# Weight chunks fetched in pairs, with rows of 8 KB, from the thirteenth chunk on

### What does this kernel compute?

```python
xn = layernorm(x)
q2 = (xn @ wq.T + bq) @ wiq.T + biq          # same for k2 and v2
k2 = (xn @ wk.T + bk) @ wik.T + bik
v2 = (xn @ wv.T + bv) @ wiv.T + biv
mask[src, dst] = softplus(edge_type_weights)[edge_type - 1]   # -inf elsewhere
attn = softmax(q2_heads @ k2_heads.T / 8 + mask)              # 16 heads of 64
x = x + (attn @ v2_heads) @ wo.T + bo
x_int = clip(round(layernorm(x) / scale), -127, 127)
out = x + (x_int * scale) @ (ternary_weight - 1).T + bias
```

### What was edited?

The host lays the weights out so that a row of one partition holds two neighbouring chunks, 8 KB, for all chunks. Chunks 0 to 11 are still fetched one by one, each as the half of such rows. From chunk 12 on one transfer brings chunks g and g + 1 into two neighbouring slots, and adds to the semaphore of the first of them alone; whoever wants either chunk waits for that one. Up to chunk 33 a pair is issued when chunk g - 6 is used up; from 34 on when the pair three ahead has landed and the old chunks of both slots are used up.

```diff
+PAIRS_FROM = 12
 LEAD = 6
 FOLLOW_TO = 34
-IN_FLIGHT = 5
+IN_FLIGHT = 6
...
+        def landing(g):
+            first = g if g < PAIRS_FROM else g - g % 2
+            return landed[first % SLOTS], 16 * (first // SLOTS + 1)
...
-            for g in range(PROJ + T):
+            def weights(g, count):
+                w, first = (w_proj, 0) if g < PROJ else (w_ternary, PROJ)
+                rows = slots[:, g % SLOTS:g % SLOTS + count, :]
+                return rows if g < PROJ else rows.bitcast(I32), w[(g - first) // 2, :, g % 2:g % 2 + count, :]
+
+            for g in range(PAIRS_FROM):
                 if g == 3:
                     sp.dma_start(const_sb[:], const).then_inc(s_const, 16)
-                if LEAD <= g < FOLLOW_TO:
+                if g >= LEAD:
                     sp.wait_ge(chunk_done, g - LEAD + 1)
-                if g >= FOLLOW_TO:
-                    sp.wait_ge(landed[(g - IN_FLIGHT) % SLOTS], 16 * ((g - IN_FLIGHT) // SLOTS + 1))
-                    sp.wait_ge(chunk_done, g - SLOTS + 1)
-                if g < PROJ:
-                    sp.dma_start(slots[:, g % SLOTS, :], w_proj[g // T, g % T]).then_inc(landed[g % SLOTS], 16)
+                sp.dma_start(*weights(g, 1)).then_inc(landed[g], 16)
+            for g in range(PAIRS_FROM, PROJ + T, 2):
+                if g < FOLLOW_TO:
+                    sp.wait_ge(chunk_done, g - LEAD + 1)
                 else:
-                    sp.dma_start(slots[:, g % SLOTS, :].bitcast(I32),
-                                 w_ternary[g - PROJ]).then_inc(landed[g % SLOTS], 16)
+                    sp.wait_ge(*landing(g - IN_FLIGHT))
+                    sp.wait_ge(chunk_done, g + 1 - SLOTS + 1)
+                sp.dma_start(*weights(g, 2)).then_inc(landed[g % SLOTS], 16)
...
             def weights_landed(g):
-                pe.wait_ge(landed[g % SLOTS], 16 * (g // SLOTS + 1))
+                pe.wait_ge(*landing(g))
...
     def chunks(w):
-        return np.asarray(w).reshape(T, P, T, P).transpose(0, 3, 2, 1).reshape(T, P, F)
+        return np.asarray(w).reshape(T // 2, 2, P, T, P).transpose(0, 4, 1, 3, 2).reshape(T // 2, P, 2, F)
```

More of the change, by code:

```diff
@@ L323, in _ @@
                 tree = w_tree[:, i]
-                pool.wait_ge(landed[g % SLOTS], 16 * (g // SLOTS + 1))
+                pool.wait_ge(*landing(g))
                 columns = slots[:, g % SLOTS, :].rearrange("p (k o) -> p k o", k=T)
@@ L416, in convert @@
                 g = PROJ + j
-                act.wait_ge(landed[g % SLOTS], 16 * (g // SLOTS + 1))
+                act.wait_ge(*landing(g))
                 nc.scalar.activation(w_bf[:, j, :], slots[:, g % SLOTS, :].bitcast(I32), ACT.Copy,
@@ L777, in sum_weights @@
                 g = WO + j
-                dve.wait_ge(landed[g % SLOTS], 16 * (g // SLOTS + 1))
+                dve.wait_ge(*landing(g))
                 nc.vector.tensor_reduce(w_sum[:, j, :], slots[:, g % SLOTS, :].rearrange("p (k o) -> p k o", k=T), AX.X,
@@ L914 @@
         "in_edges": np.ascontiguousarray(np.concatenate([edge_columns(a) for a in (src, dst, edge_type_5)], axis=1)),
-        "in_w_proj": np.stack([chunks(w) for w in (L0_gnn_wq, L0_gnn_wiq, L0_gnn_wk, L0_gnn_wik, L0_gnn_wv,
+        "in_w_proj": np.concatenate([chunks(w) for w in (L0_gnn_wq, L0_gnn_wiq, L0_gnn_wk, L0_gnn_wik, L0_gnn_wv,
                                                    L0_gnn_wiv, L0_gnn_wo)]),
```

### What did one profiled run look like?

The page is one execution under the profiler, slowest core; times in us unless marked ns, Lnnn a source line. Parts: engine busy times, 40 slices in busy tenths (PEclk is TensorE's granted clock), DMA queues, the critical chain, the costliest instruction groups (busy, mean ns, idle before and its releaser), DMA issues.

```text
span 105.7 us, 4780 instructions
## 1 busy us (share of the span) xinstructions
PE 98.1 (93%) x2110; PEld 90.7 (86%) x2110; DVE 54.5 (52%) x149; ACT 39.4 (37%) x118; POOL 33.7 (32%) x51
## 2 busy tenths in 40 slices
PE   6799989999999999999969998799999999999970
PEld 3279989999999999999949998798998899898870
DVE  0365750799525692881006960001575779386931
ACT  1340851621624426122212577455231644052420
POOL 4015055031403930000000033304999932992100
PEclk9999999999999999999999999999999999999998
DMA  2999999998999999999999999999999999300004
GB/s 72 380 408 412 409 411 406 397 350 307 322 357 402 358 353 397 391 324 338 363 415 422 403 411 406 411 405 412 409 400 409 409 411 402 158 0 6 0 0 149
DMA packets 10243, 34.87 MB, mean 330 GB/s; under 512 B 1392, under 2 KB 2032, under 8 KB 10224
## 3 DMA queue, kind: packets, MB, share of 16 engines
q1 hardware_dynamic: 9792, 34.31, 83.6%
q10 hardware_dynamic: 432, 0.27, 1.0%
HBM read 34.18 MB, written 0.39 MB: 327 GB/s over the span
## 4 chain that ended last, share of the span: by engine, by line
PE 79%; DMA 10%; DVE 4%; issue 3%; ACT 1%; DVEq 1%
PE proj_ps L455 62%; DMA slots<-in_w_proj 7%; PE mid L455 4%; DMA x_t<-in_x_turned 3%; PE mid L528 2%; PE mid L502 2%; PE mid L493 2%; PE mid L511 2%; PE mid L623 1%; PE turn_ps L518 1%; PE turn_ps L455 1%; DVE z L865 1%; PE turn_ps L589 1%; PE turn_ps L444 1%; DVE stat L857 1%
## 5 line engine op out<-in xcount | busy, mean ns | idle before, releaser
L455 PE MATMUL proj_ps<-act_t,slots 128*64 128x96 f32 x768 | 33.8, 247 | 0.2 <-issue 0.2
L455 PEld LDWEIGHTS proj_ps<-act_t,slots 128*64 128x64 f32 x768 | 32.4, 137 | 1.0 <-issue 0.6
L455 PE MATMUL proj_ps<-xn_t,slots 128*64 128x96 f32 x512 | 23.1, 247 | 2.0 <-issue 2.0
L455 PEld LDWEIGHTS proj_ps<-xn_t,slots 128*64 128x64 f32 x512 | 21.6, 137 | 2.8 <-issue 2.3
L317 POOL TENSOR_TENSOR att<-att,rsm 96x384 f32<-96x384 f32 x4 | 3.3, 823 | 31.3 <-DVE rsm L766 31.3
L691 DVE COPY_PREDICATED winner<-att 96x384 f32<-96x384 uint32 x12 | 9.8, 816 | 5.6 <-ACT att L367 4.7
L359 ACT ACTIVATE act_t<-proj_ps,small_sb 128x96 f32<-128x96 f32 x16 | 5.4, 340 | 15.2 <-PE proj_ps L455 15.2
L359 ACT ACTIVATE qk<-proj_ps,small_sb 128x96 f32<-128x96 f32 x16 | 5.4, 340 | 14.8 <-PE proj_ps L455 14.8
L298 POOL TENSOR_TENSOR src_hot<-src_is,vote_w 128x576 bf16<-128x576 bf16 x4 | 4.8, 1212 | 18.3 <-DVE src_is L681 18.3
L334 POOL TENSOR_SCALAR w_bf<-slots 128x1024 bf16<-128x1024 int32 x6 | 6.1, 1043 | 3.7 <-DVE weighted L823 3.7
L755 DVE SCALAR_TENSOR_TENSOR att<-mid,mask 96x384 f32<-96x384 f32 x4 | 2.2, 549 | 8.5 <-PE mid L502 8.4
(11 more groups left out here) (130 smaller groups left out, 132.3 us busy)
## 6 DMA issues: line engine op xcount, KB each, us to landing
slots<-in_w_proj SPq DMA_DIRECT2D x56, 512.0 KB, 6.3
slots<-in_w_ternary SPq DMA_DIRECT2D x8, 512.0 KB, 6.3
out<-res SPq DMA_DIRECT2D x2, 192.0 KB, 1.9
x_t<-in_x_turned ACTq DMA_DIRECT2D x1, 192.0 KB, 3.4
x_t<-in_x_turned SPq DMA_DIRECT2D x1, 192.0 KB, 3.2
const_sb<-in_const SPq DMA_DIRECT2D x1, 160.5 KB, 6.1
edges_sb<-in_edges ACTq DMA_DIRECT2D x1, 36.0 KB, 5.8
small_sb<-in_small ACTq DMA_DIRECT2D x1, 34.5 KB, 4.5
```

The costliest lines, as they stand in the source:

```text
L455: mm = nc.tensor.matmul(bank[c:c + D, :], slots[:, g % SLOTS, k * P + c:k * P + c + D], operand[:, k, :], start=(k == 0), stop=(k == T - 1))
```

### What were the times without the change?

| | before |
|---|---|
| time, median of 3 runs | 107.95 us (106.54 to 108.81) |
| time of the profiled execution | 107.92 us |
| its span | 105.7 us |
| TensorE busy | 98.1 us (93%) |
| VectorE, ScalarE, GpSimd busy | 54.5, 39.4, 33.7 us |
| weight transfers | 64 of 512 KB |
| read from HBM | 34.18 MB, 327 GB/s over the span |
| TensorE's share of the chain that ended last | 79%, DMA 10%, DVE 4% |

### What was predicted before the run?

From 15.14 us on TensorE was taken to set the end, with the removed transfers off its path. The sum 107.95 - 0 + 0 to 0.5 was given as 107.9 us, range 106.3 to 109.6 us.

### What happened to the run time?

The kernel now needs 2.9% more time.

The changed kernel takes 110.39 us, the median of 4 runs (109.98 to 110.82); the kernel before took 108.38 us in the same rounds (106.54 to 109.2, 4 runs). The ratio is 1.0294, 95% interval [1.0157, 1.043]: slower, by more than the noise; whether by more than 2% the interval leaves open. The profiled execution of the changed kernel took 110.58 us and has a span of 108.5 us, 2.8 us more than the 105.7 us before. In the whole text a median is taken over all runs, while a ratio leaves out runs over 1.5% above the quickest of the same kernel.

A forecast was written before the change was run, and what follows sets the result against it.

The forecast's parts named there:

- no change as the likeliest case: Whole kernel: time within 2% of before, chance 0.79; faster by over 2% 0.09, slower by over 2% 0.12.
- The two pauses of TensorE without a releaser: In the streaming part, 1.05 and 0.91 us before; claimed to stretch a little or not, adding 0 to 0.5 us.
- the stretch from 25 to 39 us: Streaming at 352 GB/s with TensorE busy for all 14.00 us; claimed that SyncE waits for TensorE, not TensorE for weights.
- larger packets: Claimed as what may stretch the two pauses in the streaming part a little, or not; 0 to 0.5 us in the sum.
- The change begins six chunks behind the last wait for weights: TensorE's last chain piece waiting for weights precedes the seventh chunk, 7.01 us; removed transfers and waits lie off this path, gain 0.
- A pair lands in 5.6 us: Up to pair 32/33: 4.3 + 1.28 us to land, 6.75 us until needed, some 1.2 us to spare.
- The slower path: Pairs landing after the median, 7.6 us: TensorE waits 0.83 us before each of 11 pairs, 9 us in all, time 117 us.
- The earlier stream from chunk 34: From chunk 34 the stream starts about two chunks (2.7 us) earlier and stays ahead; TensorE waits for neither conversion, gain nothing.

### Why was the prediction wrong?

The prediction was 107.9 us with a range up to 109.6 us, and no change as the likeliest case. The changed kernel took 110.39 us against 108.38 us, ratio 1.0294 [1.0157, 1.043].

The main cause is that TensorE gets its own instructions late. They come in packets of 16 KB, one for each block of 256 instructions, while SyncE's weight transfers keep the DMA engines busy. In the changed kernel TensorE stood for 1.70 us in chunk 13 (counted from 0), where the kernel before had no pause: the fetch began 5.58 us after TensorE crossed the preceding border, instead of 1.97 us, and 2.06 MB of weights were moved in between. That pause is over half of the 2.8 us by which the span grew. The pauses in the chain rose from 0.19 + 1.05 + 0.91 = 2.2 us to 1.70 + 1.18 + 1.35 = 4.2 us, and 1.2 us were lost ahead of them, at the seventh chunk.

That these pauses are late instructions is read from the traces: they sit at the block borders and end 1.2 to 1.6 us behind the end of a fetch in every kernel. What makes a fetch late is shown only in part. For the weights queued ahead of it speaks this: with contiguous first chunks and three pairs in flight 2.2 MB were queued at the border ahead of the one in chunk 32, the fetch began after 4.35 us, and TensorE stood for 1.22 us; with two pairs in flight as the only difference 1.1 MB were queued, the fetch began after 2.80 us, and there was no pause. Over 120 borders in ten traces, under 1.1 MB queued never went with a fetch later than 2.9 us, and over 2.0 MB went with 2.5 to 5.0 us. Rows of 8 KB are not needed for the loss: pairs in rows of 4 KB took 109.81 us, against 110.06 us with rows of 8 KB behind contiguous first chunks and 107.77 us for the kernel before. Transfers of 1 MB are not needed for the long pauses: with each pair cut into two transfers of 512 KB those in chunks 32 and 39 were 1.71 and 1.08 us, against 1.42 and 1.09 us whole.

Three things do not fit the bytes queued as the whole cause. In the kernel before, 1.5 MB were queued at that border (0.5 MB of it just issued) and in the changed one 2.2 MB, yet the fetch began after 4.21 and 4.40 us, almost alike. Single transfers issued at the pairs' times, with 2.2 MB queued there, had the fetch after 2.53 us and no pause at chunk 32 in the one execution that was profiled; its pauses added up to 2.2 us. The kernel with each pair cut into two issued transfers of the same size at the same points, but with one semaphore for a pair, and had 4.3 us. Whether that is the semaphore or the scatter of single executions was not tested. And the new layout alone, all chunks fetched one by one as half rows with the schedule of before, had pauses of 6.5 us in sum and took 112.16 us (109.93 to 114.35) against 107.77 us; its profiled execution also had a lower granted clock (0.82 of full speed from 9 to 15 us). Why a fetch behind the same bytes begins once early and once late was not found.

The Trainium skill says ("Runtime: NRT & Kernel Launch", Instruction fetch mechanics) that instructions are refilled in blocks of 16 KiB, 256 instructions, while the current one runs, and that the cost of the border is mostly hidden. The trace agrees on the size of the block and on the borders; the cost is not hidden at every border here, with pauses up to 1.70 us in the changed kernel, and the measurement decides. The Trainium skill also says ("DMA: Bandwidth & Descriptors", Queues, rings and completion order) that a DMA engine takes turns between its queues packet by packet. The trace does not show a fetch that is served in such a turn: 2.06 MB of weights, on average 129 KB for each of 16 engines, went past between the border and the fetch at 27.4 us. It does not show either when that fetch was put in its queue, so it does not refute the turns.

Step by step:

- The two pauses of TensorE without a releaser were to grow by 0 to 0.5 us, and no other was in the sum. This step failed, and it carries most of the loss. The two grew by 0.13 and 0.44 us, 0.57 us together, about as forecast; what was missing is the new pause of 1.70 us. The prediction took TensorE to be busy for all of the stretch from 25 to 39 us, as before (14.00 us); it was busy for 11.88 us. The prediction suspected larger packets; rows of 4 KB showed pauses of 0.91, 0.80, 1.49 and 1.09 us.
- The change begins six chunks behind the last wait for weights, so that nothing is lost there. This step failed too. The layout changed for the first twelve chunks as well: they are now half rows of 8 KB rows, and arrived at 330 instead of 405 GB/s from 3 to 9 us. The seventh chunk started at 16.42 instead of 15.19 us, 1.2 us. With contiguous first chunks it ended at 16.37 us, against 17.91 us in the changed kernel. What that saves in the end is small: the kernel still took 110.06 us, since TensorE now paused for 0.91 us in chunk 9. At the preceding border, in the seventh chunk, 1.7 MB were queued instead of 1.5, and the fetch began after 3.93 us instead of 2.38. The two intervals, 1.0208 [1.0156, 1.0261] without the slow start and 1.0294 [1.0157, 1.043] with it, overlap, so the share of the start in the time stays open.
- A pair lands in 5.6 us and TensorE does not wait for it. TensorE indeed waited for no weights behind the sixth chunk, but in part by luck. The first four pairs took 7.0, 8.3, 8.0 and 6.7 us to land; the later ones up to chunk 33 took 4.8 to 6.4 us. The second pair landed at about 29.4 us. TensorE reached it at about 30.5 us, behind the pause of 1.70 us; without that pause it would have waited some 0.6 us (an estimate from these times). The slower path, with a wait before each of 11 pairs and 117 us, did not come about.
- The earlier stream from chunk 34 buys nothing. Right: no time was won by it. It queues more bytes, 2.2 instead of 1.5 MB at the border ahead of the one in chunk 32, but the two pauses there grew by 0.57 us only.

How much of the time comes from the moment of issue alone was not settled. Single transfers issued at the pairs' times took 109.44 us against 108.61 us, 1.0088 [0.9923, 1.0252]; with only the times up to chunk 33 changed the ratio was 0.998 [0.9834, 1.0126]. The kernel before ran from 105.96 to 112.78 us beside them, and the two fit both no loss and much of the loss. The kernels with pairs in one or two transfers that were measured last show no clear loss either: 109.42 and 109.66 us beside 108.77 us (105.27 to 112.33) for the kernel before. The loss of about 2% rests on the changed kernel, the one with rows of 4 KB and the one with contiguous first chunks.

### What carries over to other kernels?

Idle time of TensorE without a named releaser, in the middle of a tile, at the same matmuls in kernel after kernel, was a late instruction fetch here: look for the packet of the instruction queue that ends 1.2 to 1.6 us before its end. Then try the depth of the weight queue both ways. In the kernel with contiguous first chunks, two pairs in flight instead of three from chunk 34 on removed the two pauses there (1.22 and 0.91 us), but the stream fell from 415 to 380 GB/s, the end of the kernel waited for weights, and the four times ran from 108.83 to 121.49 us. When a layout changes for later transfers, look also at those that are issued as before.

### What did the runs show that was not expected?

- Half rows of 4 KB out of rows of 8 KB came at 320 to 330 GB/s from 3 to 9 us, contiguous ones at 386 to 405 in the nine kernels that had them. From 9 to 15 us there was no such gap: 416 GB/s in the changed kernel, 406 before.
- Transfers over half the partitions (64 rows of 4 KB, 256 KB), issued by turns for the lower and the upper half, kept the DMA engines busy but moved only 264 GB/s from 60 to 100 us, against 414 from 57 to 85 us in the changed kernel; one of them took SyncE 0.60 us to issue at the median, not 0.33. The window of that kernel (busy us of the engines, clock, DMA share, GB/s):

```profile
60.00:100.00 40.00, 32.29 (x643) 29.46 (x640) 6.79 (x15) 13.54 (x55) 3.29 (x4) 0.96 1.03 264
```
